# A mixture of experts with a shared expert on one core: the slot map in the second down product, token rows turned four tiles ahead, the last expert's weights split in the expert stage

## The chip, the cores and the metric

One core of a Trainium2 chip. The metric is the time of one execution on the device in microseconds (us); lower is better. Engines: TensorE (PE: matmuls), VectorE (DVE), ScalarE (ACT), GpSimd (POOL) and SyncE (SP, which here only issues DMAs). Each runs its own program and waits on semaphores.

## The reference, cut to what matters

4096 tokens of width H = 512, 8 experts of width M = 256, the best 2 for each token; a shared expert of width 512 for all tokens; the input is added at the end.

```
scores = softmax((x @ wt.T + g @ wg.T) / 2);  topk_w, topk_idx = top_k(scores, 2), weights made to sum to 1
gp = leaky(einsum('th,ehm->etm', x, w_gate));  up = einsum('th,ehm->etm', x, w_up)
y_all = einsum('etm,emh->eth', gp * up, w_down)
y = (y_all[topk_idx, token] * topk_w).sum(1)
p = leaky(x @ sw_gate) * (x @ sw_up) @ sw_down
out = x + y + p
```

## The kernel before, in words

All products are in float32 accuracy by splitting each operand into a high and a low half of 16 bits (three passes: high x high, high x low, low x high). ACT makes the high half (a scaled copy), DVE the low half (the rest).

**Early stage** (`EARLY` = 3 groups of 512 tokens). For each group the shared expert: four gate-ups (`gate_up`, L1109, 24 matmuls each) and a down product (`down`, L1126, 48 matmuls into banks 4 to 7). Beside it DVE does the routing, and ACT and DVE split the experts' weights (`high` L569, `chunk_low` L757), in the order of the tables `HIGH_*` and `LOW_*`. A weight is two chunks: gu(e), gate and up of expert e, and dn(e), its down matrix. `rows_out` (L578, ACT) empties the four banks of the down product. `slot_map` (L1139, 64 narrow matmuls into `ps_map`) gives for each slot of the expert stage the token that goes there; `token_slots` (L941, DVE) stores it. `tile_hots` and `tile_scales` (DVE, L889 to L901) give each tile the scale of its expert.

**Expert stage** (71 tiles of 128 slots, all of one expert each; `turn` on each engine). For tile i, with U = 4 buffers and AHEAD = 3: POOL gathers the 128 token rows (`gather_x`, L468); ACT and DVE split them (`x_high_e` L621, `x_low_e` L936) into one of two buffers `xrow[i % 2]`; SP turns them by a transposing DMA (`turn_x`, L381) into one of four buffers (`xts`, in the arrays `xb` and `htx`); PE does gate and up (L1171, 12 matmuls); ACT and DVE make h from it, with its square, its scale and its two halves (L661 to L671, L984 to L1005); SP turns these (`turn_h`, L386); PE does the down product of tile i (L1185, 6 matmuls) behind the gate-up of tile i + 3; ACT copies its rows out (`y_rows` L677) and SP stores them (`store_y`, L374). The order on ACT for tile i is `gate_out(i)`, `x_high_e(i+3)`, `h_square(i)`, `y_rows(i-3)`, `h_high_e(i)`. `x_high_e(i)` waits until tile i - 2, which used the same `xrow` buffer, has been turned. In four of the tiles SP also loads a quarter of the fourth token group (`load_piece`, L391) into the one buffer `x_piece` (in `htx`); ACT (L699) and DVE (L1017) split it at the end of the next odd tile.

**Late stage** (five groups): shared expert as before, and for each token tile POOL gathers its two expert rows (`turn_y`, L504 and L508), DVE adds them with their weights (`combine`, L1026 and L1029) to the token's row in `z`, loaded by SP (L422); DVE adds the shared expert (`add_p` L932) and SP stores (L434). In the first three of these groups (`WIDE`) the tiles of the early groups, which lie in `acc`, are combined too; their input rows x have been added to `acc` by an accumulating DMA of POOL (`add_x`, L462) in the early stage.

## Time and profile before

| | |
|---|---|
| time, median of 3 runs | 635.66 us (632.86 to 635.75) |
| the profiled execution | 636.72 us, span 634.9 us |
| PE busy | 586.1 us (92%) |
| DVE, ACT, POOL busy | 407.9, 322.3, 182.1 us |
| chain that ended last | PE 41%, DMA 21%, DVE 18%, ACT 9% |

The span goes from the first to the last instruction. Busy is the time in which an engine computes; a share of the span says nothing of which engine is waited for in a stage. The early stage lasts to about 162 us, the expert stage to about 478, the late one to the end.

### The profile page before, as it was taken

Reading aid. Unit: us, or ns where it says so; the run is one execution under the profiler, and the core shown is the slowest. Engines: PE = TensorE matmul, PEld = TensorE weight load, DVE = VectorE, ACT = ScalarE, POOL = GpSimd, SP = SyncE. Lnnn points to the kernel's source line nnn. Section 1 sums busy time; section 2 is a strip of 40 time slices with the busy share of each in tenths; the row PEclk is TensorE's granted clock in tenths of the full one; section 3 lists DMA queues with packets and bytes.
Section 4 is the critical chain, followed back from the end, with each engine's and each line's share of the span. In section 5 each row is a group of like instructions: output and inputs, shape, how many; then the busy total and the mean of one; then the engine's idle time right before and its main releaser. Section 6 shows DMA issues by size and latency. Waiting matters only on the chain.

```text
span 634.9 us, 9965 instructions
## 1 busy us (share of the span) xinstructions
PE 586.1 (92%) x2594; PEld 288.1 (45%) x2594; DVE 407.9 (64%) x895; ACT 322.3 (51%) x603; POOL 182.1 (29%) x259
## 2 busy tenths in 40 slices
PE   6999997599789779999999998999999999999997
PEld 1234635366334324444444443444444646464745
DVE  2688679638765465666666665666534868687745
ACT  3638985516455466666666665666542222222220
POOL 0000011203622122223322232222006756565500
PEclk9999999869789999999999999999999999999999
DMA  8959788864789779998999999999938696969541
GB/s 296 401 199 371 239 297 239 267 164 165 140 206 211 191 200 209 248 228 220 250 213 251 231 227 201 230 205 226 213 97 295 203 325 192 316 192 313 161 153 66
DMA packets 175563, 143.68 MB, mean 226 GB/s; under 512 B 119776, under 2 KB 136160, under 8 KB 175520
## 3 DMA queue, kind: packets, MB, share of 16 engines
q1 hardware_dynamic: 162992, 104.60, 61.9%
q0 software_dynamic: 12528, 38.54, 23.3%
q8 instruction: 22, 0.36, 0.2%
q14 instruction: 21, 0.17, 0.1%
HBM read 88.19 MB, written 27.00 MB: 181 GB/s over the span
## 4 chain that ended last, share of the span: by engine, by line
PE 41%; DMA 21%; DVE 18%; ACT 9%; issue 5%; SPq 5%; DVEq 0%; POOL 0%; ACTq 0%; POOLq 0%
PE bank L1171 18%; PE bank L1109 8%; PE bank L1185 7%; DMA xb<-xb 5%; DMA htx<-xb 5%; PE bank L1126 4%; DVE wexp L757 3%; DMA htx<-in_xT 2%; PE bank L1088 2%; DMA wexp<-in_xT 2%; ACT wexp L552 2%; DMA area<-in_x 2%; DVE gs_t L924 2%; DVE gs_t L922 2%; DMA out_dram<-area 1%
## 5 line engine op out<-in xcount | busy, mean ns | idle before, releaser
L1171 PE MATMUL bank<-wexp,xb 128*128 x432 | 101.5, 386 | 13.8 <-DMA xb<-xb 9.5
L1171 PE MATMUL bank<-wexp,htx 128*128 x420 | 98.0, 384 | 11.2 <-DMA htx<-xb 11.2
L1109 PE MATMUL bank<-htx,swgu 128*128 128x512 f16 x480 | 104.6, 379 | 0.0
L1185 PE MATMUL bank<-wexp,area 128*128 x426 | 103.2, 379 | 0.0
L468 POOL DMA_INDIRECT area<-in_x,idx_e x71 | 73.7, 1038 | 37.3 <-issue 31.6
L1171 PEld LDWEIGHTS bank<-wexp,xb 128*128 128x128 f16 x432 | 41.9, 99 | 69.4 <-issue 22.9
L508 POOL DMA_INDIRECT wexp<-slot_rows,idx_c x64 | 68.2, 1066 | 16.1 <-issue 13.7
L1109 PEld LDWEIGHTS bank<-htx,swgu 128*128 128x128 f16 x480 | 46.6, 98 | 56.8 <-DVE htx L804 0.5
L465 POOL COPY idx_e<-slot_tok 128x1 int32 (+1 forms) x71 | 15.3, 216 | 193.4 <-DVE xb L936 176.0
L1171 PEld LDWEIGHTS bank<-wexp,htx 128*128 128x128 f16 x420 | 40.5, 99 | 64.8 <-issue 19.3
L1109 PE MATMUL bank<-xb,swgu 128*128 128x512 f16 x288 | 65.4, 387 | 1.5 <-DVE gs_t L924 1.1
L936 DVE SCALAR_TENSOR_TENSOR xb<-area,scale,xb 128x512 f16<-128x512 f32 x71 | 52.9, 746 | 20.5 <-ACT xb L621 20.3
L621 ACT ACTIVATE xb<-area,scale 128x512 f16<-128x512 f32 x71 | 50.7, 716 | 28.4 <-DMA xb<-xb 11.8
L1185 PEld LDWEIGHTS bank<-wexp,area 128*128 128x128 f16 x426 | 41.7, 98 | 50.3
L984 DVE SCALAR_TENSOR_TENSOR gs_t<-gs_t 128x256 f32<-128x256 f32 x71 | 30.1, 424 | 45.9 <-ACT gs_t L661 45.9
L1126 PE MATMUL bank<-swd,ht_late 128*128 128x512 f32 x240 | 56.9, 395 | 1.8 <-DVE ht_late L928 1.8
L611 ACT ACTIVATE gs_t<-bank,inv_sh 128x512 f32<-128x512 f32 x32 | 21.9, 684 | 70.0 <-PE bank L1109 70.0
L661 ACT ACTIVATE gs_t<-bank,inv_gu 128x256 f32<-128x256 f32 x71 | 33.5, 472 | 46.6 <-PE bank L1171 46.5
L1005 DVE SCALAR_TENSOR_TENSOR gs_t<-htx,h_scale,gs_t 128x256 f16<-128x256 f32 x71 | 34.4, 485 | 30.3 <-ACT gs_t L671 30.3
L1126 PEld LDWEIGHTS bank<-swd,ht_late 128*128 128x128 f32 x240 | 44.9, 188 | 12.4 <-DVE ht_late L928 2.6
L677 ACT ACTIVATE area<-bank,y_scale 128x512 f32<-128x512 f32 x71 | 47.5, 669 | 1.1 <-PE bank L1185 1.1
L922 DVE SCALAR_TENSOR_TENSOR gs_t<-gs_t 128x512 f32<-128x512 f32 x32 | 22.0, 688 | 36.4 <-ACT gs_t L611 36.4
(154 smaller groups left out, 673.8 us busy)
## 6 DMA issues: line engine op xcount, KB each, us to landing
slot_rows<-area SPq DMA_DIRECT2D x71, 256.0 KB, 2.8
htx<-in_xT SPq DMA_DIRECT2D x6, 1024.0 KB, 7.6
area<-in_w_down SPq DMA_DIRECT2D x10, 512.0 KB, 6.0
area<-in_x SPq DMA_DIRECT2D x20, 256.0 KB, 5.6
out_dram<-area SPq DMA_DIRECT2D x20, 256.0 KB, 4.7
wexp<-in_w_gate SPq DMA_DIRECT2D x9, 512.0 KB, 5.5
wexp<-in_w_up SPq DMA_DIRECT2D x9, 512.0 KB, 7.4
wexp<-in_xT SPq DMA_DIRECT2D x4, 1024.0 KB, 13.7
```

What stands on the lines that cost most here:

```text
L468: nc.gpsimd.indirect_dma_start(out=xg[:, b % 2, :], out_offset=None, in_=x, in_offset=bass.IndirectOffsetOnAxis(ap=idx_e[:, b:b + 1], axis ...
L508: nc.gpsimd.indirect_dma_start(out=yg[:, b, k, :], out_offset=None, in_=slot_rows, in_offset=bass.IndirectOffsetOnAxis(ap=idx_c[:, n:n + 1 ...
L621: A(xrow[:, b % 2, 0, :], xg[:, b % 2, :], C, scale=scale[:, X:X + 1]).then_inc(exhi_ok, 1)
L661: A(ge[:, b % 2, :], ps_gu[b][:, 0:M], C, scale=inv_gu[:, bass.ds(i, 1)]).then_inc(eg_ok, 1)
L677: A(ysb[:, b, :], ps_y[b][:, :], C, scale=y_scale[:, b:b + 1]).then_inc(ey_ok, 1)
L922: V.scalar_tensor_tensor(g, g, SLOPE, g, ALU.mult, ALU.max).then_inc(lg_ok, 1)
L936: V.scalar_tensor_tensor(xrow[:, b % 2, 1, :], xg[:, b % 2, :], scale[:, X:X + 1], xrow[:, b % 2, 0, :], ALU.mult, ALU.subtract).then_inc( ...
L1005: V.scalar_tensor_tensor(hrow[:, b % 2, 1, :], h, h_scale[:, c], hrow[:, b % 2, 0, :], ALU.mult, ALU.subtract).then_inc(ehlo_ok, 1)
L1109: last = mm(ps[b][:, :], swgu[:, which, wp, k, m * P:(m + 1) * P], xhl[:, xp, k, :], start=n == 0, stop=n == 3 * KH - 1)
L1126: last = mm(ps_p[t][:, :], ht[:, hp, m, t * P:(t + 1) * P], swd[:, wp, m, :], start=m == 0 and n == 0, stop=m == KS - 1 and n == 2)
L1171: last = mm(ps_gu[b][:, :], xts[b][:, xp * KH + k, :], w, start=n == 0, stop=n == 3 * KH - 1)
L1185: last = mm(ps_y[b][:, :], hts[:, b, hp * KM + m, :], w, start=n == 0, stop=n == 3 * KM - 1)
```

## The change

1. The slot map's bank is bank 1 (of the gate-ups) instead of bank 4, and PE does it ahead of the last quarter of the second down product; `token_slots` and the scales of the last chunks stand in DVE's list behind that product's gate-ups; `tile_hots` and `tile_scales` too, with another scratch place.
2. gu(7) and dn(7) leave the tables of the early stage. In the expert stage SP loads them in `PIECES` = 6 pieces into `x_piece` (tiles 4 to 14, each even one), ACT and DVE split them; the four pieces of the fourth token group follow in tiles 16 to 22. PE waits for them at tile 32.
3. Token rows are gathered, split and turned `X_AHEAD` = 4 tiles ahead, and SP's order in a tile is `turn_h`, `turn_x`, `store_y`.
4. The early tiles' x is loaded by SP (`x_old`) in the late stage and added by an operation of POOL.
5. Loops over groups and tiles (`Fori`) that were left are written out.

```
-        ps_..., ps_map = bank[6:8], bank[4], bank[5], bank[7], bank[6], bank[4]
+        ps_..., ps_map = bank[6:8], bank[4], bank[5], bank[7], bank[6], bank[1]
-HIGH_DOWN = [[], [dn(2), gu(3), dn(3)], [gu(7), dn(7)]]
+HIGH_DOWN = [[], [dn(2), gu(3), dn(3)], []]
@@ sync
+            def load_last(n):
+                if n:
+                    sp.wait_ge(last_lo_ok, n)
+                if n < KH:
+                    sp.dma_start(x_piece[:, 0:M], w_gate[LAST_E, n * P:(n + 1) * P, :]).then_inc(last_in, 16)
+                    sp.dma_start(x_piece[:, M:2 * M], w_up[LAST_E, n * P:(n + 1) * P, :]).then_inc(last_in, 16)
+                else:
+                    sp.dma_start(x_piece, w_down[LAST_E, (n - KH) * P:(n - KH + 1) * P, :]).then_inc(last_in, 16)
...
                     i = j * U + b
+                    turn_h(i, b)
+                    if i + X_AHEAD < TILES:
+                        turn_x(i + X_AHEAD, b, False)
                     if not (static and i < AHEAD):
                         store_y(i - AHEAD, (b - AHEAD) % U)
-                    if not last:
-                        turn_x(i + AHEAD, (b + AHEAD) % U, static and i + AHEAD < U)
-                    turn_h(i, b)
-                    if static and U <= i < U + 2 * KH and i % 2 == 0:
-                        load_piece((i - U) // 2)
+                    if i in range(U, U + 2 * PIECES, 2):
+                        load_last((i - U) // 2)
+                    if i in range(X_AT, X_AT + 2 * KH, 2):
+                        load_piece((i - X_AT) // 2)
@@ gpsimd
             def add_x(t):
-                pool.wait_ge(p_ok, t + 1)
-                nc.gpsimd.dma_start(acc[:, t, :], x[t * P:(t + 1) * P, :], accum_op=ALU.add).then_inc(x_added, 16)
+                pool.wait_ge(xr_in[t % TPG], 16 * (t // TPG + 1))
+                nc.gpsimd.tensor_tensor(acc[:, t, :], acc[:, t, :], x_old[:, t % TPG, :], ALU.add).then_inc(x_added, 1)
...
+                    turn_y((g - EARLY) * YW + n, n, tiles[n + 1])
+                    if n % 2:
+                        add_x((g - EARLY) * TPG + n // 2)
@@ scalar
-                    if not last:
-                        x_high_e(i + AHEAD, (b + AHEAD) % U, j * 32 + 16 * ((b + AHEAD) // 2 + 1),
-                                 j * 16 + 16 * ((b + AHEAD - 2) // U + 1))
+                    if i + X_AHEAD < TILES:
+                        x_high_e(i + X_AHEAD, b, 16 * ((i + X_AHEAD) // 2 + 1), 16 * ((i + X_AHEAD - 2) // U + 1))
...
+                    if i - 1 in range(U, U + 2 * PIECES, 2):
+                        n = (i - U) // 2
+                        act.wait_ge(last_in, 16 * (n + 1 + min(n + 1, KH)))
+                        A(last_part(n, 0), x_piece, C, scale=last_scale(n)).then_inc(last_hi_ok, 1)
@@ tensor
             def down(g):
...
-                    if m == 0 and early(g) and g == 2:
-                        pe.wait_ge(map_ok, 1)
+                    if m == KS - 1 and early(g) and g == 1:
+                        slot_map()
...
-                pe.wait_ge(p_ok, 2 * TPG)
+                pe.wait_ge(h_ok, 2 * KS)
...
-            pe.wait_ge(lo_ok, CHUNKS)
+            pe.wait_ge(lo_ok, gu(LAST_E))
```

PE, from the second group's gate-ups (`<-xb,swgu`) to the third's down product; `<-wexp` is the slot map. Before:

```order
L1109 MATMUL bank<-xb,swgu 128x512 x96
L1126 MATMUL bank<-swd,ht_early 128x512 x48
L1109 MATMUL bank<-xb,swgu 128x512 x24
L1139 MATMUL bank<-wexp 128x71 x64
L1109 MATMUL bank<-xb,swgu 128x512 x72
```

and in the change:

```order
L1148 MATMUL bank<-xb,swgu 128x512 x96
L1165 MATMUL bank<-swd,ht_early 128x512 x36
L1178 MATMUL bank<-wexp 128x71 x64
L1165 MATMUL bank<-swd,ht_early 128x512 x12
L1148 MATMUL bank<-xb,swgu 128x512 x96
```

The map moved from behind a gate-up to ahead of the last 12 matmuls of the down product.

SP in two tiles of the expert stage, the first an even one with a piece (the DMA into `htx` from an input); transposes into `xb` or `htx` are token rows, into `area` the rows of h. Before:

```order
L374 DMA slot_rows<-area 128x512
L381 DMA_TRANSPOSE xb<-xb 128x8x128
L386 DMA_TRANSPOSE area<-gs_t 128x4x128
L391 DMA htx<-in_xT 128x512
L374 DMA slot_rows<-area 128x512
L381 DMA_TRANSPOSE htx<-xb 128x8x128
```

and in the change:

```order
L402 DMA_TRANSPOSE area<-gs_t 128x4x128
L397 DMA_TRANSPOSE xb<-xb 128x8x128
L390 DMA slot_rows<-area 128x512
L408 DMA htx<-in_w_gate 128x256
L409 DMA htx<-in_w_up 128x256
L402 DMA_TRANSPOSE area<-gs_t 128x4x128
L397 DMA_TRANSPOSE xb<-xb 128x8x128
L390 DMA slot_rows<-area 128x512
```

The rows of h now go first in a tile, the token rows second, the store third and the piece last.

POOL in a wide group of the late stage; the copy makes the indices, the DMAs gather from `slot_rows`. Before, this pair repeats without anything between:

```order
L504 COPY idx_c<-pos 128x2
L508 DMA wexp<-slot_rows,idx_c 128x512 x2
```

and in the change, behind each second pair:

```order
L534 COPY idx_c<-pos 128x2
L538 DMA wexp<-slot_rows,idx_c 128x512 x2
L497 TENSOR_TENSOR acc<-acc,wexp 128x512
L534 COPY idx_c<-pos 128x2
L538 DMA wexp<-slot_rows,idx_c 128x512 x2
```

An addition stands in POOL's order between the second and the third gather of a group, and so on.

## Rows read from the trace of the kernel before

**Rows 1.** Windows: us; busy us (x instructions) by engine; granted clock, DMA share, GB/s

```profile
205.00:247.00 42.00, 31.91 (x143) 13.38 (x144) 22.02 (x68) 22.87 (x53) 9.50 (x17) 1.00 0.86 202
247.00:330.00 83.00, 82.01 (x380) 36.75 (x379) 53.00 (x169) 54.61 (x126) 24.42 (x42) 1.00 1.05 230
```

**Rows 2.** Waits of PE: waiter <- waited for: us in total, times, longest

```profile
PE bank L1171 <- DMA htx<-xb: 11.2, 10, 2.7
PE bank L1171 <- DMA xb<-xb: 9.5, 9, 2.2
```

**Rows 3.** Timeline of PE, 108 to 177: start, us, what, idle before and releaser

```profile
108.31 4.28 PE L1126 MATMUL bank<-swd,ht_early 128*128 128x512 f32 x12 [3.19 <-DVE ht_early L928]
...
125.08 8.81 PE L1139 MATMUL bank<-wexp 128*128 128x71 f16 x64 [6.93 <-ACT acc L578]
...
166.29 7.78 PE L1171 MATMUL bank<-wexp,xb 128*128 x24 [4.06 <-issue]
176.73 7.04 PE L1171 MATMUL bank<-wexp,htx 128*128 x24 [2.66 <-DMA htx<-xb]
```

**Rows 4.** Timeline of PE in the expert stage, 205 to 220

```profile
205.78 2.76 PE L1171 MATMUL bank<-wexp,xb 128*128 x12 [0.97 <-DMA xb<-xb]
...
210.62 2.76 PE L1171 MATMUL bank<-wexp,htx 128*128 x12 [0.78 <-DMA htx<-xb]
...
216.84 2.76 PE L1171 MATMUL bank<-wexp,htx 128*128 x12 [2.16 <-DMA htx<-xb]
```

**Rows 5.** Timeline of DVE, early stage

```profile
106.12 0.75 DVE L924 SCALAR_TENSOR_TENSOR gs_t<-bank,inv_sh,gs_t 128x512 f32<-128x512 f32 x1
...
163.85 1.28 DVE L757 SCALAR_TENSOR_TENSOR wexp<-area,scale,wexp 128x1024 f16<-128x1024 f32 x1
```

**Rows 6.** Timeline of DVE, expert stage: the low half of h

```profile
201.31 0.48 DVE L1005 SCALAR_TENSOR_TENSOR gs_t<-htx,h_scale,gs_t 128x256 f16<-128x256 f32 x1 [0.45 <-ACT gs_t L671]
...
212.04 0.48 DVE L1005 SCALAR_TENSOR_TENSOR gs_t<-htx,h_scale,gs_t 128x256 f16<-128x256 f32 x1 [0.44 <-ACT gs_t L671]
...
245.84 0.48 DVE L1005 SCALAR_TENSOR_TENSOR gs_t<-htx,h_scale,gs_t 128x256 f16<-128x256 f32 x1 [0.39 <-ACT gs_t L671]
```

**Rows 7.** Timeline of SP's issues, expert stage: start, us in the queue

```profile
201.27 1.31 SPq L381 DMA_TRANSPOSE xb<-xb  x1
202.69 1.20 SPq L386 DMA_TRANSPOSE area<-gs_t  x1
203.94 0.57 SPq L391 DMA_DIRECT2D htx<-in_xT  x1
...
205.13 1.53 SPq L381 DMA_TRANSPOSE htx<-xb  x1
...
211.57 0.32 SPq L374 DMA_DIRECT2D slot_rows<-area  x1
212.00 2.30 SPq L381 DMA_TRANSPOSE htx<-xb  x1
...
237.13 1.32 SPq L381 DMA_TRANSPOSE xb<-xb  x1
```

**Rows 8.** Timeline of ACT, expert stage: a piece, and token rows

```profile
208.06 0.72 ACT L699 ACTIVATE htx<-htx,scale 128x512 f16<-128x512 f32 x1 [3.89 <-DMA htx<-in_xT]
...
243.43 0.72 ACT L621 ACTIVATE xb<-area,scale 128x512 f16<-128x512 f32 x1 [1.96 <-DMA xb<-xb]
```

**Rows 9.** Late stage: timelines of POOL and DVE, a group of the page, a DMA issue row

```profile
521.57 0.47 POOL L504 COPY idx_c<-pos 128x2 int32 x1 [5.10 <-DVE area L1029]
...
553.10 0.75 DVE L1026 SCALAR_TENSOR_TENSOR area<-wexp,wts,area 128x512 f32<-128x512 f32 x1 [4.29 <-DMA area<-in_x]
...
L508 POOL DMA_INDIRECT wexp<-slot_rows,idx_c x64 | 68.2, 1066 | 16.1 <-issue 13.7
...
wexp<-slot_rows,idx_c POOLq DMA_INDIRECT x64, 4.5
```

**Rows 10.** Windows, as rows 1, of the slot map

```profile
125.00:134.00 9.00, 8.92 (x65) 8.79 (x66) 5.59 (x5) 3.98 (x4) 2.29 (x3) 0.50 1.03 249
```

More of the change, by code:

```diff
@@ L304, in chunk_parts, with last_part, last_scale @@
             return st, gu_part(e, 0), gu_part(e, 1)
+        def last_part(n, part):
+            if n < KH:
+                return gu_part(LAST_E, part)[:, n * 2 * M:(n + 1) * 2 * M]
+            return dn_part(LAST_E, part)[:, (n - KH) * H:(n - KH + 1) * H]
+        def last_scale(n):
+            c = gu(LAST_E) if n < KH else dn(LAST_E)
+            return scale[:, c:c + 1]
         @block.sync
@@ L368, in _ @@
             load_x(2)
-            for n in range(gu(2), CHUNKS):
+            for n in range(gu(2), gu(LAST_E)):
                 load_chunk(n)
@@ L407, in _ @@
             turn_x(2, 2, True)
+            turn_x(3, 3, True)
             for j in range(TURNS - 1):
@@ L419, in late @@
                         sp.wait_ge(exlo_ok, TILES)
-                    if first and t == TPG // 2:
-                        sp.wait_ge(ey_mm, TILES)
                     sp.dma_start(z[:, t, :], x[bass.ds((g * TPG + t) * P, P), :]).then_inc(z_in[t], 16)
+                    if first_old is not None:
+                        if first and t == 0:
+                            sp.wait_ge(ey_mm, TILES)
+                        if not first:
+                            sp.wait_ge(x_added, first_old + t - TPG + 1)
+                        o = first_old + t
+                        sp.dma_start(x_old[:, t, :], x[o * P:(o + 1) * P, :]).then_inc(xr_in[t], 16)
                 if not last:
@@ L436, in _ @@
             late(EARLY, first=True, first_old=0, q0=0)
-            with sp.Fori(EARLY + 1, EARLY + WIDE) as g:
+            for g in range(EARLY + 1, EARLY + WIDE):
                 late(g, first_old=g * TPG - TPG * EARLY, q0=g * YW - YW * EARLY)
@@ L479, in _ @@
             sums(FIRST_SUM, CHUNKS)
-            for t in range(2 * TPG):
-                add_x(t)
             pool.wait_ge(map_ok, 1)
@@ L491, in _ @@
                 turn_x(b, b)
-                add_x(2 * TPG + 2 * b - 4)
-                add_x(2 * TPG + 2 * b - 3)
-            with pool.Fori(1, TURNS - 1) as j:
-                for b in range(U):
-                    turn_x(j * U + b, b)
+            for i in range(U, TILES - LAST):
+                turn_x(i, i % U)
             for b in range(LAST - 1):
@@ L716, in _ @@
                 h_high(EARLY * KS + m, m, ht_late)
-            with act.Fori(EARLY + 1, NG) as g:
+            for g in range(EARLY + 1, NG):
                 x_high(g)
@@ L975, in _, with expert_h @@
                     chunk_low(n)
-            tile_hots()
-            tile_scales(1)
-            tile_scales(0)
+                    if n == dn(1):
+                        token_slots()
+                        chunk_scales(FIRST_SUM, CHUNKS, 4)
+                if g == 1:
+                    tile_hots()
+                    tile_scales(1)
+                    tile_scales(0)
             dve.wait_ge(tiles_ok, 1)
-            def expert_h(i, b, first, last=False):
+            def expert_h(i, b, first):
                 g, h = ge[:, b % 2, :], he[:, b % 2, :]
@@ L989, in expert_h @@
                                        ).then_inc(eh_ok, 1)
-                if not last:
-                    x_low_e(i + AHEAD, (b + AHEAD) % U)
+                if i + X_AHEAD < TILES:
+                    x_low_e(i + X_AHEAD, b)
                 c = slice(b, b + 1)
@@ L1021, in _, with combine @@
                 dve.wait_ge(ey_ok, i - AHEAD)
-                expert_h(i, b, False, last=True)
-            def combine(rows, c, q, b, turns):
+                expert_h(i, b, False)
+            def combine(rows, c, q, b, turns, old=False):
+                if old:
+                    dve.wait_ge(x_added, c + 1)
                 dve.wait_ge(yg_in[b], turns * 32)
@@ L1049, in late @@
                             row = acc[:, bass.ds(first_old + t, 1), :].rearrange("p o h -> p (o h)")
-                            combine(row, first_old + t, q, n % YB, turns)
+                            combine(row, first_old + t, q, n % YB, turns, old=True)
                         n += 1
@@ L1054, in late @@
                     add_p(z[:, t, :], g, t)
-            dve.wait_ge(x_added, 16 * EARLY * TPG)
             late(EARLY, 0, first_old=0)
-            with dve.Fori(EARLY + 1, EARLY + WIDE) as g:
+            for g in range(EARLY + 1, EARLY + WIDE):
                 late(g, g * YW - YW * EARLY, first_old=g * TPG - TPG * EARLY)
@@ L1222, in _ @@
             down(EARLY)
-            with pe.Fori(EARLY + 1, NG) as g:
+            for g in range(EARLY + 1, NG):
                 for m in range(KS):
```

61 lines of the change are left out of this document (35 added, 26 removed).

## The prediction

> **What bounds the kernel now.** I read the windows of the expert stage first, then TensorE's (PE's) waits, then its timeline around each wait, and last what SyncE (SP), ScalarE (ACT) and VectorE (DVE) did at the same moments. In the window 247 to 330 PE is busy 82.01 of 83 us with 380 matmuls at the full clock [rows 1]. A tile is 18 matmuls, so 82.01/(380/18) = 3.885 us a tile: that is PE's own rate, and where it holds nothing else matters. In 205 to 247 PE is busy 31.91 of 42 us [rows 1], so 10.1 us are lost. The waits say to what: 11.2 + 9.5 us in the expert stage for DMAs that write the turned token rows (`htx<-xb`, `xb<-xb`) [rows 2]. About 10.1 lie in 205 to 247 and 2.66 ahead of tile 2 [rows 3], which leaves some 7.8 us spread over the remaining 220 us. Earlier there are 3.19 us ahead of the last quarter of the second down product, 6.93 ahead of the slot map and 4.06 ahead of the first expert tile [rows 3]. The 24 matmuls behind that last one take 7.78 us, where 12 take 2.76 later [rows 3, 4].
>
> **The slot map.** Before, PE finishes the second down product, does a gate-up and then waits until ACT has emptied all four accumulators (bank 4 is one of them), and ACT is late because it waits for a weight. With the map in bank 1 it needs only the h of that group, which DVE has at 106.12 + 0.75 = 106.87 [rows 5]; PE stood idle from 105.12 to 108.31 there anyway. So the 8.81 us map begins at 106.9, and of 6.93 + 3.19 us of idling about 1.8 stays: 8.3 us saved. `token_slots` on DVE now stands behind the split of dn(1). It delays that list by a microsecond or two, and the tile scales (five operations, some 4 us) stand there too. DVE then runs close to what PE needs (h of the ninth and tenth gate-up), which may give back a microsecond.
>
> **The last weights.** Before, PE's first expert tile waits for all splits, and DVE's second-last ends at 163.85, with one of 1.28 us behind it and the tile scales behind that [rows 5]; PE starts at 166.29. Two splits (gu(7), dn(7)) and the scales leave this place, so PE starts as soon as tile 0's rows are turned: the 4.06 us wait goes, and with the 8.3 the first tile starts 12.4 us earlier. Tile 2 no longer waits on the scales (2.66 us), and part of the slow matmuls should go. I take 3 us more: **-15.5 us** at tile 3. Bounds: -8 (only the slot map) and -20.
>
> The split returns in the expert stage as six pieces ahead of the four of the late token group. What a piece costs is in the trace. ACT takes a piece at the end of an odd tile and stands until it has landed; everything of the next tile queues behind it, on ACT and on DVE. The cycle is closed: the low half of h is done at 201.31 + 0.48 = 201.79 [rows 6], the piece is issued at 203.94 [rows 7] and used at 208.06 [rows 8], 4.12 us later, and the next low half of the same parity is done at 212.04 + 0.48 = 212.52 [rows 6], 4.46 us after that. That is 10.73 us from low half to low half, for a pair of tiles, where PE needs 7.77. In the changed order SP waits for the low half first. Then it issues turn_h (1.20 us), turn_x (1.31), store_y (0.33) and only then the piece, with 0.1 us between issues: 3.2 us from low half to piece, before it was 2.15. The cycle becomes 3.2 + 4.12 + 4.46 = 11.8 us. The four gate/up pieces are two DMAs, 0.6 us more: 12.4. Ten pieces: 4 x 12.4 + 6 x 11.8 = 120.4 us for 20 tiles. Before, the same 20 tiles took 4 x 10.7 + 12 x 3.885 = 89.4. **+31.0 us.** Nothing hides this, since the engine that waits is the one that PE's next inputs come from. Bounds: +17 (six more pieces at the old loss of 2.9) and +40.
>
> **Four tiles ahead.** This seems to give PE 3.9 us of slack on every turned tile. But rows are split into two halves of `xrow`, so ACT's first operation on tile i+4 waits until tile i+2 has been turned, and on ACT and DVE it stands ahead of tile i's h. So there is a loop over two tiles: low half of h(i-2) -> turn_h issue -> turn_x(i+2) issue -> landing -> ACT on rows i+4 -> low half of h(i) -> turn_h. Before, turn_x(i+3) hung on store_y(i-3), which waits for an earlier operation of ACT, and not on the low half. Its price: turn_h 1.20, gaps 0.2, landing, and 243.43 to 245.84 + 0.48 = 2.89 us from the row operation to the low half [rows 6, 8]. The landing: turns issued at 201.27, 205.13 and 212.00 [rows 7] released PE at 205.78, 210.62 and 216.84 [rows 4], so 4.5, 5.5 and 4.8 us with 0.13 of start: 4.8 mean. One issued at 237.13 took 6.2 [rows 7, 8]. Sum: 1.20 + 0.2 + 4.8 + 2.89 = 9.1 us for two tiles, 4.53 a tile, against 3.885. The loop binds from a landing of 3.5 us on; none of the four is that short. For tiles 24 to 66 (43): 43 x 4.53 = 194.8, against 43 x 3.885 + 7.8 = 174.9 before. **+19.9 us.** Bounds: landing 4.0 gives 4.15 a tile and +3.5; 5.5 gives 4.9 and +36.
>
> **The late stage.** Twelve accumulating DMAs of POOL become twelve loads on SP and twelve additions on POOL, ahead of the combine that needs them. An addition of 128x512 was not run on POOL here. DVE's two-input operation on that shape takes 0.75 us [rows 5, 9], POOL's index copy 0.47 [rows 9]; I take 1.2 and keep 0.5 to 2. The Trainium skill (GPSIMD Engine Reference, Elementwise — side-by-side cycle accounting) gives 4497 ns for such an add over 2048 elements, so an estimate of 1.1 us by that page; the sum would not move. More than the addition costs its place: POOL's add for old tile 0 waits for that load, and gathers 2 and 3 are queued behind it. Before, POOL was through with those and idle for 5.10 us before 521.57, while DVE waited 4.29 for the next group's rows at 553.10 [rows 9]. Now gathers 2 and 3 start when the rows have landed: 1.2 + two pairs at 2 x 1.07 us and their landing of 4.5 [rows 9] end about 3 us behind the point where DVE wants them, in two groups, and a little in the first. **+7 us** (0 to 13).
>
> **Sum.** The profiled execution is 636.7 (span 634.9), 1 us over the runs' median of 635.66. 636.7 - 15.5 + 31.0 + 19.9 + 7 = 679.1. The start of the x loop in tiles 0 to 3 costs some, and the last four tiles, without a turn, give some back; PE's buffers of three to four tiles absorb 2 or so. I say **676 us**.
>
> **Rivals.**
> (a) Forecast, pieces and x loop both bind: 676, own range 655 to 697, chance 0.58.
> (b) The x loop doesn't bind, because DMAs that are less crowded land in under 3.5 us; pieces cost as above. 679.1 - 19.9 - 7.8 = 651. For it: SP has less to do at a slower pace. Against: the landings of [rows 4, 7] are from the slow stretch already. 0.16.
> (c) The other side: the lead of four tiles absorbs the pieces too, since PE has a tile more in hand, and they cost what four cost before. 636.7 - 15.5 - 7.8 + 7 = 620. It decides if ACT's cycle with a piece is under 7.8 us, that is if a piece lands 4 us sooner after the low half; the order on SP makes it later. 0.10, with weaker mixtures.
> (d) PE's clock falls in the pieces' stretch. It was 0.50 in 125 to 134, behind the 6.93 us wait [rows 10], but 1.00 in 205 to 247 with 10.1 us of short idling [rows 1]. At the half clock a tile is 7.77 us, over the 6.0 of the ACT cycle: up to 20 x 1.75 = +35, 713; half of it 696. Idle time per tile would be twice that of 205 to 247. The Trainium skill (TensorE: Matmul & The Clock Gate, HAM oscillation — how this bites in real kernels) says that a stream broken over and over by DMA waits falls back to half rate; the trace agrees for one long wait only. 0.12.
> (e) Small: the changes cancel, 633 to 639, 0.04.
>
> **Numbers.** 3 us (0.5%) is about what a measurement of this kernel tells from no change. Faster: (c), 0.10. Same 0.04. Slower 0.86. The range must take in (b) at 651 and the lower half of (d): 648 to 702.
>
> **What would show it.** Right: the slot map right at 107 with no wait behind it; the first expert tile near 154; ACT waiting 4 us or more for `htx` ten times, each pair of tiles about 12 us; afterwards a period of 9 us for two tiles, ACT's row operation released by the DMA that turned rows two tiles earlier; DVE waiting in the late stage for gathers or for POOL. Wrong: PE at 3.9 us a tile behind the last piece, or the pieces' pairs under 9 us. A landing of turn_x under 4 us behind turn_h would break my term of +19.9.

## The result and the profile after

The changed kernel takes 680.61 us (median of 4 runs, 676.56 to 685.5) against 635.68 (632.86 to 635.75): a ratio of 1.072, 95% interval 1.064 to 1.080. It is 7% slower. Some executions of any kernel run in a slower state; every ratio with its interval compares fast ones alone, while the medians and ranges of the experiments take in all. The profiled execution took 685.5 us, the longest of the four. The page of the kernel after, its span and the busy time of each engine:

```profile
span 683.7 us, 9660 instructions
PE 600.6 (88%) x2594; PEld 290.7 (43%) x2594; DVE 413.4 (60%) x899; ACT 318.2 (47%) x607; POOL 184.2 (27%) x259
```

Busy time hardly tells it. What tells it is when DVE is through with the low half of h of certain tiles, since this stands on every cycle of the expert stage. Here are these rows of the kernel after, for tiles 4, 24, 66 and 70 (start, length, then what DVE waited for just before):

```profile
180.49 0.48 DVE L1037 SCALAR_TENSOR_TENSOR gs_t<-htx,h_scale,gs_t 128x256 f16<-128x256 f32 x1 [0.39 <-ACT gs_t L699]
...
305.03 0.48 DVE L1037 SCALAR_TENSOR_TENSOR gs_t<-htx,h_scale,gs_t 128x256 f16<-128x256 f32 x1 [0.45 <-ACT gs_t L699]
...
483.05 0.48 DVE L1037 SCALAR_TENSOR_TENSOR gs_t<-htx,h_scale,gs_t 128x256 f16<-128x256 f32 x1 [0.39 <-ACT gs_t L699]
...
495.21 0.48 DVE L1037 SCALAR_TENSOR_TENSOR gs_t<-htx,h_scale,gs_t 128x256 f16<-128x256 f32 x1 [0.45 <-ACT gs_t L699]
```

The same four operations of the kernel before:

```profile
190.84 0.48 DVE L1005 SCALAR_TENSOR_TENSOR gs_t<-htx,h_scale,gs_t 128x256 f16<-128x256 f32 x1 [0.45 <-ACT gs_t L671]
...
282.13 0.48 DVE L1005 SCALAR_TENSOR_TENSOR gs_t<-htx,h_scale,gs_t 128x256 f16<-128x256 f32 x1 [0.39 <-ACT gs_t L671]
...
453.39 0.48 DVE L1005 SCALAR_TENSOR_TENSOR gs_t<-htx,h_scale,gs_t 128x256 f16<-128x256 f32 x1 [0.45 <-ACT gs_t L671]
...
468.93 0.48 DVE L1005 SCALAR_TENSOR_TENSOR gs_t<-htx,h_scale,gs_t 128x256 f16<-128x256 f32 x1 [0.45 <-ACT gs_t L671]
```

Their ends cut the span of any version into five stretches. The last column names what lies in each:

| stretch | before | after | difference | what is in it |
|---|---|---|---|---|
| to tile 4 | 191.3 | 181.0 | -10.3 | early stage, start of the x loop |
| tile 4 to 24 | 91.3 | 124.5 | +33.2 | the ten pieces |
| tile 24 to 66 | 171.3 | 178.0 | +6.7 | x loop alone |
| tile 66 to 70 | 15.5 | 12.2 | -3.3 | no turned x any more |
| tile 70 to the end | 165.5 | 188.0 | +22.5 | late stage |
| span | 634.9 | 683.7 | +48.8 | |

Each column is one trace, and traces vary in code that is the same. The third quarter of the second down product starts at 102.08 in before and at 104.49 in the kernel of experiment 4, which differs from before only later on; in after it starts at 104.35. And the x loop alone took 171.3 us in before, but 167.5 and 165.3 in two kernels (experiments 5 and 4) that have nothing changed in it.

**The start.** PE's timeline of the kernel after, around the slot map and at the first expert tiles, to be read beside [rows 3] (x64 is the map, L1212 and L1226 the experts' products):

```profile
104.35 3.06 PE L1165 MATMUL bank<-swd,ht_early 128*128 128x512 f32 x12 [0.27 <-DVE ht_early L959]
109.29 8.92 PE L1178 MATMUL bank<-wexp 128*128 128x71 f16 x64 [1.88 <-DVE gs_t L955]
...
156.09 5.60 PE L1212 MATMUL bank<-wexp,xb 128*128 x24 [0.97 <-DMA xb<-xb]
163.27 5.35 PE L1212 MATMUL bank<-wexp,htx 128*128 x24 [1.58 <-DMA htx<-xb]
```

The map waits 1.88 us instead of 6.93 and the first expert tile 0.97 instead of 4.06. Four tiles' gate-ups are through at 168.6.

**The pieces.** ACT's waits in the kernel after, over the whole span (for what, total us, times, longest us); the first two are for turned token rows, the last three the pieces:

```profile
ACT xb L649 <- DMA xb<-xb: 37.0, 21, 4.2
ACT xb L649 <- DMA htx<-xb: 32.7, 17, 4.0
ACT htx L730 <- DMA htx<-in_xT: 23.4, 4, 7.4
...
ACT wexp L726 <- DMA htx<-in_w_up: 19.3, 4, 5.6
...
ACT wexp L726 <- DMA htx<-in_w_down: 11.0, 2, 5.8
```

Ten waits, 53.7 us in all. PE's waits have changed their name. Before, PE waited for turned token rows [rows 2]; now for turned h (`gs_t`), the last link behind ACT and DVE:

```profile
PE bank L1226 <- DMA area<-gs_t: 42.2, 27, 2.9
PE bank L1165 <- DVE ht_late L959: 14.3, 4, 4.8
...
PE bank L1212 <- DMA htx<-xb: 4.4, 4, 1.6
...
PE bank L1212 <- DMA xb<-xb: 2.8, 3, 1.3
```

One cycle in full, on SP's queue (issue start, length). A low half ends at 242.72:

```profile
242.81 1.20 SPq L402 DMA_TRANSPOSE area<-gs_t  x1
244.12 1.24 SPq L397 DMA_TRANSPOSE htx<-xb  x1
245.41 0.57 SPq L390 DMA_DIRECT2D slot_rows<-area  x1
246.03 0.42 SPq L411 DMA_DIRECT2D htx<-in_w_down  x1
...
254.83 1.20 SPq L402 DMA_TRANSPOSE area<-gs_t  x1
```

The piece is issued 3.3 us behind the low half; ACT has it at 250.28, and the low half of two tiles later is done at 254.74: 12.0 us for a pair of tiles. ACT's row for that piece, and the longest such wait:

```profile
250.28 0.72 ACT L726 ACTIVATE wexp<-htx,scale 128x512 f16<-128x512 f32 x1 [5.19 <-DMA htx<-in_w_down]
...
264.51 0.72 ACT L730 ACTIVATE htx<-htx,scale 128x512 f16<-128x512 f32 x1 [7.40 <-DMA htx<-in_xT]
```

**The late stage.** POOL in the kernel after, the first and the third addition of the first group and the first of the second, answering to [rows 9]:

```profile
520.54 1.28 POOL L497 TENSOR_TENSOR acc<-acc,wexp 128x512 f32<-128x512 f32 x1 [9.70 <-issue]
...
534.67 1.27 POOL L497 TENSOR_TENSOR acc<-acc,wexp 128x512 f32<-128x512 f32 x1
...
558.72 1.27 POOL L497 TENSOR_TENSOR acc<-acc,wexp 128x512 f32<-128x512 f32 x1 [8.47 <-DMA wexp<-in_x]
```

"issue" means that nothing the profile shows held the engine; still POOL stood 9.70 us in front of its first addition. DVE and PE pay for it:

```profile
521.86 0.75 DVE L1066 SCALAR_TENSOR_TENSOR acc<-wexp,wts,acc 128x512 f32<-128x512 f32 x1 [6.73 <-POOL acc L497]
...
534.64 1.87 DVE L959 TENSOR_TENSOR ht_late<-gs_t,ht_late 128x512 fp32r<-128x512 f32 x1 [0.70 <-ACT ht_late L643]
...
542.75 1.97 DVE L1069 SCALAR_TENSOR_TENSOR area<-wexp,wts,area 128x512 f32<-128x512 f32 x1
```

```profile
526.23 5.49 PE L1165 MATMUL bank<-swd,ht_late 128*128 128x512 f32 x12 [3.10 <-DVE ht_late L959]
536.56 5.49 PE L1165 MATMUL bank<-swd,ht_late 128*128 128x512 f32 x12 [4.84 <-DVE ht_late L959]
```

Those 12 matmuls take 5.49 us after each such wait, where 12 of the same kind take 3.06 in the early rows above. The granted clock over the first of them is half of what it is elsewhere (columns as in [rows 1]):

```profile
526.20:531.70 5.50, 5.47 (x12) 3.81 (x12) 2.19 (x3) 0.00 (x0) 4.71 (x7) 0.50 0.68 202
```

**The clock.** Windows of the kernel after: the pieces, the x loop alone, the late stage (us; PE, PEld, DVE, ACT, POOL busy; granted clock; DMA share; GB/s):

```profile
181.00:305.00 124.00, 89.96 (x377) 35.34 (x375) 55.24 (x169) 56.12 (x130) 22.65 (x40) 0.96 0.77 173
305.00:483.00 178.00, 163.60 (x743) 70.35 (x742) 103.95 (x336) 107.07 (x253) 46.65 (x81) 1.00 1.00 215
496.00:683.00 187.00, 168.49 (x725) 96.60 (x723) 119.69 (x160) 36.99 (x58) 97.07 (x107) 0.94 0.63 209
```

With 34 of 124 us idle in the pieces' stretch, the clock there is 0.96 on average. The late stage of the kernel before, for comparison with the last row:

```profile
469.00:634.00 165.00, 160.76 (x729) 92.20 (x727) 111.63 (x161) 37.48 (x59) 79.56 (x95) 1.00 0.66 217
```

PE is busy 7.7 us longer there after the change with as many matmuls, at a clock of 0.94 and not 1.00, and idle 14.3 us longer (18.5 against 4.2).

### The profile page after: what moved, and what is told of

The parts are those of the page before. It is cut to its first block, busy times and chain, and to the rows that moved or that the text cites. A ratio compares the mean times of both kernels' runs of the same rounds, so it can differ in the third digit from the quotient of the medians.

```text
span 683.7 us, 9660 instructions
## 1 busy us (share of the span) xinstructions
PE 600.6 (88%) x2594; PEld 290.7 (43%) x2594; DVE 413.4 (60%) x899; ACT 318.2 (47%) x607; POOL 184.2 (27%) x259
## 4 chain that ended last, share of the span: by engine, by line
DMA 21%; PE 19%; DVE 16%; SPq 11%; POOL 11%; ACT 11%; issue 10%; DVEq 0%; POOLq 0%; ACTq 0%
POOL wexp L538 8%; SPq L402 6%; PE bank L1148 6%; DMA xb<-xb 6%; DMA htx<-xb 6%; DMA htx<-in_xT 4%; PE bank L1127 4%; PE bank L1165 4%; SPq L397 3%; DVE xb L967 2%; DVE wexp L789 2%; DMA htx<-in_w_up 2%; ACT gs_t L699 2%; ACT xb L649 2%; DVE gs_t L1037 2%
## 5 line engine op out<-in xcount | busy, mean ns | idle before, releaser
L1226 PE MATMUL bank<-wexp,area 128*128 x426 | 105.6, 385 | 42.3 <-DMA area<-gs_t 42.2
L1212 PE MATMUL bank<-wexp,xb 128*128 x432 | 100.6, 383 | 4.6 <-DMA xb<-xb 2.8
L1212 PE MATMUL bank<-wexp,htx 128*128 x420 | 98.0, 384 | 5.7 <-DMA htx<-xb 4.4
L500 POOL COPY idx_e<-slot_tok 128x1 int32<-128x1 int32 x71 | 14.3, 201 | 279.1 <-DVE xb L967 250.2
L1226 PEld LDWEIGHTS bank<-wexp,area 128*128 128x128 f16 x426 | 39.5, 98 | 100.6 <-issue 58.9
L1165 PE MATMUL bank<-swd,ht_late 128*128 128x512 f32 x240 | 64.9, 432 | 14.3 <-DVE ht_late L959 14.3
L503 POOL DMA_INDIRECT area<-in_x,idx_e x71 | 69.7, 982 | 16.7 <-POOL idx_e L500 10.8
L1212 PEld LDWEIGHTS bank<-wexp,xb 128*128 128x128 f16 x432 | 41.2, 99 | 60.1 <-issue 15.0
L1212 PEld LDWEIGHTS bank<-wexp,htx 128*128 128x128 f16 x420 | 40.4, 99 | 60.0 <-issue 15.6
L1148 PE MATMUL bank<-xb,swgu 128*128 128x512 f16 x288 | 63.2, 379 | 1.5 <-DVE gs_t L955 1.1
L1165 PEld LDWEIGHTS bank<-swd,ht_late 128*128 128x128 f32 x240 | 49.7, 209 | 27.6 <-DVE ht_late L959 16.3
L643 ACT ACTIVATE ht_late<-gs_t 128x512 fp32r<-128x512 f32 x20 | 12.6, 629 | 75.6 <-DVE gs_t L955 75.6
L1148 PEld LDWEIGHTS bank<-xb,swgu 128*128 128x128 f16 x288 | 27.7, 98 | 35.9 <-DVE gs_t L955 2.1
L693 ACT ACTIVATE gs_t<-htx 128x256 f32<-128x256 f32 x71 | 28.9, 407 | 20.3 <-DVE htx L1020 20.2
```

Source lines behind the costliest of these rows:

```text
L503: nc.gpsimd.indirect_dma_start(out=xg[:, b % 2, :], out_offset=None, in_=x, in_offset=bass.IndirectOffsetOnAxis(ap=idx_e[:, b:b + 1], axis ...
L693: A(ge[:, b % 2, :], he[:, b % 2, :], ACT.Square, accum_out=h_sq[:, b:b + 1]).then_inc(hsq_ok, 1)
L1148: last = mm(ps[b][:, :], swgu[:, which, wp, k, m * P:(m + 1) * P], xhl[:, xp, k, :], start=n == 0, stop=n == 3 * KH - 1)
L1165: last = mm(ps_p[t][:, :], ht[:, hp, m, t * P:(t + 1) * P], swd[:, wp, m, :], start=m == 0 and n == 0, stop=m == KS - 1 and n == 2)
L1212: last = mm(ps_gu[b][:, :], xts[b][:, xp * KH + k, :], w, start=n == 0, stop=n == 3 * KH - 1)
L1226: last = mm(ps_y[b][:, :], hts[:, b, hp * KM + m, :], w, start=n == 0, stop=n == 3 * KM - 1)
```

## The experiments

Each kernel differs from the changed kernel ("after"), or from the one before, by the diff shown, cut to the lines that matter. The runs of before that the ratios take had medians of 634.4 to 635.8. Stretches are cut as in the table above, from one trace for each kernel.

**1. The additions of the late stage as DMAs, as before.**

```
-                pool.wait_ge(xr_in[t % TPG], 16 * (t // TPG + 1))
-                nc.gpsimd.tensor_tensor(acc[:, t, :], acc[:, t, :], x_old[:, t % TPG, :], ALU.add)
+                pool.wait_ge(p_ok, t + 1)
+                nc.gpsimd.dma_start(acc[:, t, :], x[t * P:(t + 1) * P, :], accum_op=ALU.add)
...
             sums(FIRST_SUM, CHUNKS)
+            for t in range(2 * TPG):
+                add_x(t)
...
                 turn_x(b, b)
+                add_x(2 * TPG + 2 * b - 4)
+                add_x(2 * TPG + 2 * b - 3)
```

They are issued at their old places: eight ahead of the expert stage, four behind the first gathers.

> The changed kernel, but with the early tiles' x added as before: twelve accumulating DMAs of POOL in the early stage, no x_old loads, no additions of POOL in the late stage. Theory: the late part (from the last expert tile's h to the end: 165.5 us before, 188.0 after) is longer by 22.5 us because of POOL's additions, their place and their first use; then this kernel takes 681 - 22 = 659 us (655 to 662) and its late part 165 to 167. Rival 1: only the 7 us of my prediction's term hang on the additions: about 673. Rival 2: the late part is longer since loops are written out or since the stores of the expert stage end later: 676 or more.

665.98 us (661.93 to 667.74), ratio 1.048 [1.037, 1.058], a little above what I expected. The late stretch fell from 188.0 to 162.7, so that term is +22.5 to +25 and not +7, and written-out loops have no part in it. But the start came 9 us later (tile 4 at 190.1, not 181.0). PE's timeline of this kernel shows it:

```profile
160.53 2.76 PE L1208 MATMUL bank<-wexp,xb 128*128 x12 [1.31 <-DMA xb<-xb]
172.50 8.29 PE L1208 MATMUL bank<-wexp,htx 128*128 x24 [9.21 <-DMA htx<-xb]
```

The accumulating DMAs stand among the first gathers on POOL, and the third tile's rows come 9.21 us late. So moving the additions away earned 9 us at the start, which no step of mine had named, and cost 25 at the end. The four behind the first gathers are what costs the 9 us: experiment 12 has the eight ahead of the expert stage and not these four, and tile 4 is at 181.0 there, as in after.

**2. One tiny addition on POOL long before.**

```
             sums(FIRST_SUM, CHUNKS)
+            pool.wait_ge(cst_in, 48)
+            nc.gpsimd.tensor_tensor(warm[:, :], cst[:, 0:2], cst[:, 2:4], ALU.add)
```

> The changed kernel with one more operation: POOL adds two columns (128x2) right behind its last sums, some 50 us before it has anything else to do. Theory: the 9.70 us that POOL stands ahead of its first addition in the late stage is code that it loads for that kind of operation, once; taken early it is hidden, so the late part is shorter by 7 to 10 us and the kernel takes 671 to 674 us. Rival: POOL waits there for x_old to land (its queue of loads is deep at that point): no change, 678 to 683, and the 9.7 us stay in the late stage.

679.19 us (675.51 to 681.78), 1.069 [1.058, 1.079]. POOL's rows of this kernel, the tiny addition and the first one of the late stage:

```profile
104.44 1.60 POOL L517 TENSOR_TENSOR warm<-cst 128x2 f32<-128x2 f32 x1 [8.97 <-issue]
...
513.59 1.27 POOL L498 TENSOR_TENSOR acc<-acc,wexp 128x512 f32<-128x512 f32 x1
```

The wait went with the first tensor operation of this kind, even at 128x2, and did not come back: it is paid once. It isn't a wait for `x_old`, which was the rival. Why POOL stands there, no run shows. The late stretch is 8.5 us shorter (179.5). The median fell by only 1.4 us, less than expected and less than runs of one kernel differ; in the profiled run the stretches ahead of tile 70 took 2.8 us longer than in after's. The 8.5 us are shown for the stretch, not for the whole.

**3. The piece issued first in its tile.**

```
                     i = j * U + b
+                    if i in range(U, U + 2 * PIECES, 2):
+                        load_last((i - U) // 2)
+                    if i in range(X_AT, X_AT + 2 * KH, 2):
+                        load_piece((i - X_AT) // 2)
                     turn_h(i, b)
...
-                    if i in range(U, U + 2 * PIECES, 2):
-                        load_last((i - U) // 2)
-                    if i in range(X_AT, X_AT + 2 * KH, 2):
-                        load_piece((i - X_AT) // 2)
```

> The changed kernel with SP's order in a tile piece, turn_h, turn_x, store_y instead of turn_h, turn_x, store_y, piece. Each piece is then issued as soon as the one before it has been split, some 7 us before ACT wants it, instead of 3.2 us behind the low half of h. Theory: the pieces' price (33 us over tiles 4 to 24) is ACT standing until the piece has landed; it goes, and the kernel takes 648 to 654 us, ACT's waits for htx pieces near 0. Rival 1: the price is the work itself or the turned rows' loop over two tiles: 672 or more with ACT's waits for pieces gone. Rival 2: the piece delays the turns behind it in SP's queue and takes back half: 660 to 668.

644.44 us (642.31 to 649.19), 1.014 [1.005, 1.023]: 36 us less than after, from the order of two lines. Tile 4 to 24 fell from 124.5 to 88.6. The piece's buffer is free before the low half is done (at 247.26 against 250.21 in the rows below), so SP need not stand in `turn_h`'s wait ahead of it. What ACT waits for pieces in all fell from 53.7 us to 2.4. SP and ACT of this kernel, one piece; the low half is done after the piece is out:

```profile
249.76 0.42 SPq L418 DMA_DIRECT2D htx<-in_xT  x1
250.31 1.20 SPq L402 DMA_TRANSPOSE area<-gs_t  x1
```

```profile
254.44 0.72 ACT L730 ACTIVATE htx<-htx,scale 128x512 f16<-128x512 f32 x1 [0.84 <-DMA htx<-in_xT]
```

**4. The same in the kernel before, alone.** In SP's `turn`, `load_piece` moved from the end of the tile to its start.

```
+                    if static and U <= i < U + 2 * KH and i % 2 == 0:
+                        load_piece((i - U) // 2)
                     if not (static and i < AHEAD):
                         store_y(i - AHEAD, (b - AHEAD) % U)
...
-                    if static and U <= i < U + 2 * KH and i % 2 == 0:
-                        load_piece((i - U) // 2)
```

> The kernel before with one edit: in a tile, SP issues the piece ahead of store_y, turn_x and turn_h. Theory: the 10.1 us that PE loses in 205 to 247 are ACT waiting for four pieces; the stretch from the low half of tile 4 to that of 24 falls from 91.3 to about 80, and the time to 625 (623 to 628). Rival: the piece only moves the wait, since it goes ahead of turn_x in SP's queue: 632 or more.

627.64 us (625.61 to 631.99), 0.990 [0.982, 0.997]. The time is as expected, but tile 4 to 24 took 85.8 instead of 91.3, half of the fall that I expected. Another 6.0 us lie in tiles 24 to 66 (165.3), which the edit doesn't touch.

**5. The slot map's part alone, in the kernel before.**

```
-                    if s == 2 * KS + 1:
-                        token_slots()
-                        chunk_scales(FIRST_SUM, CHUNKS, 4)
...
+                    if n == dn(1):
+                        token_slots()
+                        chunk_scales(FIRST_SUM, CHUNKS, 4)
...
+                    if m == KS - 1 and early(g) and g == 1:
+                        slot_map()
```

> The kernel before with the slot map's part alone: bank 1, in the second down product ahead of its last quarter, token_slots behind the split of dn(1). Theory: of PE's 6.93 + 3.19 us of idle time 1.9 stays, and as the splits behind it are ready in time the gain reaches the end: 636 - 8 = 628 us (626 to 630). Rival: the splits of gu(7), dn(7) and the tile scales set the start of the expert stage, and take back half or more: 632 to 636.

628.85 us (626.83 to 632.66, 10 runs), 0.991 [0.987, 0.995], which is 5.6 us. The map waits 1.88 us here too, and the first expert tile starts at 159.95, against 166.29 before and 156.09 in after.

**6. Four tiles ahead with the new order on SP, in the kernel before.**

```
-                    if not (static and i < AHEAD):
-                        store_y(i - AHEAD, (b - AHEAD) % U)
-                    if not last:
-                        turn_x(i + AHEAD, (b + AHEAD) % U, static and i + AHEAD < U)
                     turn_h(i, b)
+                    if i + X_AHEAD < TILES:
+                        turn_x(i + X_AHEAD, b, False)
+                    if not (static and i < AHEAD):
+                        store_y(i - AHEAD, (b - AHEAD) % U)
```

> The kernel before with one part of the change alone: token rows gathered, split and turned four tiles ahead, and SP's order turn_h, turn_x, store_y, piece. Theory of my prediction (a loop over two tiles through turn_h and turn_x of 9.1 us): the 43 tiles behind the pieces take 195 us instead of 175, the four pieces 1 us more each, so 655 us or more. Theory after the changed kernel's trace, in which turn_x lands 3.5 us after its issue and not 4.8: the loop is as long as PE's two tiles (7.8 us), the tiles behind cost 3 us more, the pieces 4, the first tiles some: 638 to 645. Rival, that of the change's idea: the lead takes away PE's waits of 7.8 us and the kernel is faster: 628 to 633.

656.66 us (653.04 to 659.56), 1.030 [1.021, 1.040]: 6.9 us at the start, 9.5 in tiles 4 to 24 (four pieces), 9.0 in 24 to 66, less 4.4 in the rest. My prediction's theory had said 655 or more, but with 20 us in the x loop, so that its total came right here by luck too.

**7. The same lead with the old order on SP.** `store_y`, then `turn_x(i + 4)`, then `turn_h`.

> The kernel before with rows four tiles ahead and SP's order kept (store_y, turn_x, turn_h, piece). With e5_x4_alone (656.7) it splits that part into lead and order. Theory: the order costs some 12 us in the tail and 1 us a piece, the lead itself gives 5: 636 to 642, as the start of the stage is some 5 us later with either. Rival: the lead costs (rows compete for the two halves of xrow and the gathers): 650 or more.

635.9 us (629.32 to 643.16, 10 runs), 0.996 [0.991, 1.001]. All of the 20 us of experiment 6 belong to the order. The lead by itself does nothing that shows in the time. Tile 24 to 66 took 166.6, which is 4.7 less than in before's trace and no less than in experiments 4 and 5, which have no such lead: a gain by it isn't shown. Counted from the third quarter of the second down product, the start is 1.7 us longer than before, and 5.9 in experiment 6.

**8. The old order on SP in the kernel after.**

```
-                    turn_h(i, b)
-                    if i + X_AHEAD < TILES:
-                        turn_x(i + X_AHEAD, b, False)
                     if not (static and i < AHEAD):
                         store_y(i - AHEAD, (b - AHEAD) % U)
+                    if i + X_AHEAD < TILES:
+                        turn_x(i + X_AHEAD, b, False)
+                    turn_h(i, b)
```

> The changed kernel with SP's order of before in a tile: store_y, turn_x (of tile i+4), turn_h, piece. Theory: a piece is then issued 2.15 us behind the low half of h and not 3.2, so ten pieces cost 10 us less; turn_x does not hang on the low half any more, but lands later since the store is ahead of it (5 us against 3.5), so the tiles behind gain little. 668 to 672 us, the stretch from the low half of tile 4 to that of 24 about 114 us instead of 124.5. Rival: the order is all that costs, and all of the pieces' 33 us goes: 648. Rival: the order doesn't matter: 678 or more.

671.44 us (661.92 to 676.92), 1.057 [1.048, 1.067]; the ratio rests on two of four executions, 661.92 and 670.65. Tile 4 to 24 fell to 111.9, as the cycle says. Tile 24 to 66 fell to 165.5, by 12.5 us, more than I expected: the x loop does bind in the new order. This trace is of the fastest of its executions and after's of its slowest, so the stretches differ by more in all (23.6 us) than the times do (9 to 14). But the other traces bear the loop's part out. Tile 24 to 66 took 175.2 to 180.3 us in the six kernels with the new order and no accumulating DMAs in the stretch (after, experiments 1, 2, 3, 6 and 12), and 165.3 to 171.3 in five with the old one (before, experiments 4, 5, 7 and 8). Experiment 11, also with the old order, is outside of this with 183.7; its trace is of its longest execution, 647.35 us.

**9. Pieces first, and the additions as DMAs spread over the expert stage.**

```
             for i in range(U, TILES - LAST):
                 turn_x(i, i % U)
+                if i in range(ADD_AT, ADD_AT + 2 * EARLY * TPG, 2):
+                    add_x((i - ADD_AT) // 2)
```

> The changed kernel with pieces issued first in a tile, and with x of the early tiles added by POOL's accumulating DMAs, one in each second tile from 26 on (late_old had them around the start of the expert stage, where four of them stood between the first gathers). Theory: the parts add up. 680.6 - 36 (load first) - 23 to 25 (late stage) = 620 to 622 us, and the start of the expert stage keeps its 10 us over the kernel before. Rival: the accumulating DMAs disturb turns or gathers in the expert stage, whose queues are full: 628 or more. Rival: with the pieces gone from ACT's path another loop shows: tail above 180 us.

642.5 us (637.77 to 646.47, 10 runs), 1.011 [1.007, 1.015]: a miss by 20 us. Start (178.2) and end (162.9) are as hoped, but tile 24 to 66 took 194.6. ACT in this kernel, held by one turn that was issued at 301.68, 6.1 us before:

```profile
307.75 0.72 ACT L645 ACTIVATE xb<-area,scale 128x512 f16<-128x512 f32 x1 [4.73 <-DMA htx<-xb]
```

One accumulating DMA was issued at 300.28. Twelve of them cost 16.3 us against experiment 3's 178.3, some 1.4 us each.

**10. The same with the old order on SP.** Experiment 9 with the three calls ordered as in 8, the piece ahead of them.

> The same as e9_spread, with store_y, turn_x, turn_h behind the piece. It tells what the order of turn_h ahead of turn_x is worth when nothing else holds the stage. Theory: turn_x no longer hangs on the low half of h and has a tile more of lead, so ACT's waits for turned rows (92 us in load_first) fall under 20 and PE's waits in the tail go: 4 to 8 us faster than e9_spread. Rival: turn_x lands later behind the store, and it is the same within 2 us or slower.

647.14 us (640.83 to 651.47), 1.013 [1.000, 1.027]; tile 24 to 66 took 197.5. The order that gains 12.5 us in experiment 8 gains nothing beside accumulating DMAs.

**11 and 12. The parts that paid, together.** Pieces first, eight additions as DMAs ahead of the expert stage and four in the first late group:

```
             sums(FIRST_SUM, CHUNKS)
+            for t in range(2 * TPG):
+                add_x(t)
...
-                    if n % 2:
-                        add_x((g - EARLY) * TPG + n // 2)
+                    if g == EARLY and n % 2:
+                        add_x(2 * TPG + n // 2)
```

Experiment 11 has the order `store_y`, `turn_x`, `turn_h`; experiment 12 the new one.

> Slot map and last weights as in the change, four tiles ahead, in a tile the piece first and then store_y, turn_x, turn_h; x of the early tiles by POOL's accumulating DMAs: eight in the early stage as before the change, the last four in the late stage between gathers, none in the expert stage. Theory, parts from the runs so far: low half of tile 4 at 177, 24 at 267, 66 at 433 (the tail of 165.5 us of old_order), 70 at 448, late stage 165: span 612, time 613 to 616. Rival: the tail of old_order was short because the pieces' stretch left PE's buffers full, or the early additions delay the start again as in late_old (9 us): 622 or more.

634.3 us, but from 613.42 to 647.35 over six executions, too far apart for an interval. One execution met the expectation. The result is inconclusive.

> The same as e11_best but turn_h, turn_x, store_y behind the piece. Theory: turn_h ahead of turn_x ties turn_x to the low half of h; the tail is 178 us instead of 165.5, so 10 to 13 us more than e11_best: 624 to 628. Rival: e9 and e10 differed by 4 us the other way, so the order matters little once pieces are out of the way: within 3 us of e11_best.

624.12 us (620.14 to 624.58), 0.980 [0.973, 0.988]: 12 us faster than before and 56 faster than after. Its windows over the pieces and over the x loop:

```profile
180.00:270.00 90.00, 84.20 (x382) 35.77 (x381) 59.43 (x178) 60.21 (x136) 24.28 (x42) 1.00 1.11 244
270.00:444.00 174.00, 162.99 (x745) 71.07 (x744) 102.59 (x333) 105.78 (x248) 46.17 (x80) 1.00 1.01 219
```

PE idles 5.8 of 90 us beside the same ten pieces, where in after it idled 34 of 124. Whether the old order would be faster here, as experiment 8 suggests, stays open with experiment 11.

## Why the prediction was right, and where it was so by luck

I said 676 (648 to 702), with the sum at 679.1; it is 680.61. The term of the pieces held, that of the start was 5 us too good, and the other two, by the table, were 13 us too much and 16 too little and cancelled. That the total came so near is luck. The profiled execution, against which the stretches are cut, lies 4.9 us above its median; against it the sum was 6.4 us too low (48.8 us of span were added, where the terms gave 42.4).

- **Slot map and start: -15.5 forecast.** The slot map's gain held: 6.93 us of waiting became 1.88, and experiment 5 measured the part alone as 5.6 us in the time (634.4 to 628.85) and 6.3 at the first expert tile, against 8.3. The rest of the change brings the first tile another 3.9 us, where the forecast had 4.06. The map began at 109.29 rather than 106.9 and the first tile at 156.09 rather than 154, but after's trace was 2.3 us late already ahead of the map, no more than traces of the same code differ by. Counted from there, tile 4 is 12.6 us earlier and not 10.3. What is missing from the 15.5 includes the x loop, which works from the first tiles: the order costs 4.2 us up to tile 4 between experiments 6 and 7, and 1.7 between after and experiment 8, both counted from there. The forecast named that cost without pricing it. The removal of POOL's accumulating DMAs from the first gathers, worth 9 us (experiment 1), was not in it at all. Here too two omissions met.
- **Pieces: +31.0 forecast, +33.2 measured.** This step was right in size and in cause (forecast 120.4 against 89.4 us, measured 124.5 against 91.3). The pair shown took 12.0 us where the cycle gave 11.8. The three parts of the cycle were 3.3 (forecast 3.2), 4.25 (4.12) and 4.46 (4.46). Experiment 3 took the issue out of the chain behind the low half and 35.9 us went; experiment 8 shortened it and 12.6 went. Rival (c), that the lead absorbs the pieces, is excluded by the +33.2, and what these two took away confirms the cause. My condition for it, "if a piece lands 4 us sooner after the low half", is just what experiment 3 brings about.
- **Four tiles ahead: +19.9 forecast, +6.7 measured.** The step that failed is the landing of 4.8 us, taken from rows in which the turn stood behind a store of 256 KB. In tiles 24 to 66 of the kernel after, 34 turns of x released a waiting ACT, on average 3.89 us after their issue began (2.83 to 6.52). Two turns on SP, and the operations of ACT that they released:

```profile
382.80 1.24 SPq L397 DMA_TRANSPOSE htx<-xb  x1
...
390.04 1.24 SPq L397 DMA_TRANSPOSE xb<-xb  x1
```

```profile
385.75 0.72 ACT L649 ACTIVATE xb<-area,scale 128x512 f16<-128x512 f32 x1 [1.62 <-DMA htx<-xb]
...
395.43 0.72 ACT L649 ACTIVATE xb<-area,scale 128x512 f16<-128x512 f32 x1 [3.15 <-DMA xb<-xb]
```

  The first landed after 2.95 us and the other after 5.39. With 3.89 the loop is 1.20 + 0.2 + 3.89 + 2.89 = 8.18 us for two tiles, and 178.0/42 x 2 = 8.48 was measured; PE alone needs 7.77. What is over may come of this: a short landing can't be banked, because PE sets the pace then, and a long one is paid in full. No run separates it. The mechanism stands, at half the size: the loop forecast 190.3 us for these 42 tiles (the prediction counted 43), PE's pace is 163.2, and 178.0 was measured. Experiment 8 measures it directly: 12.5 us of this stretch go with the order. The difference to before shows less, since before's own trace is long there: against the 167.5 and 165.3 of experiments 5 and 4 it is 10.5 to 12.7. Rival (b), that the loop doesn't bind and gives back 7.8, is excluded by this and by experiments 7 and 8.

  The kept traces also tell why the turns land sooner. Time from issue to landing of these turns (least, median, most) in the x loop of after (305 to 483 us), with the turn of h in front of them, and below it in that of experiment 8 (289.4 to 454.9), with the store in front:

```profile
DMA to landing us min/median/max: 2.7/3.5/6.4
```

```profile
DMA to landing us min/median/max: 2.7/4.9/7.0
```

  Less traffic isn't the reason. In tiles 4 to 24 of experiment 8 the DMAs moved 190 GB/s and the median was 4.9 us too, while in those of experiment 12, with the turn of h in front, they moved 245 GB/s and it was 3.8. It goes with the order on SP; whether the store in front or something else in the order does it isn't separated.
- **Late stage: +7 forecast, +22.5 measured, 25 in experiment 1.** The step that failed is "1.2 us plus held gathers". The addition itself was well sized: 1.27 to 1.31 us. The Trainium skill (GPSIMD Engine Reference, Elementwise — side-by-side cycle accounting) led to an estimate of 1.1 and the measured rows decide. Missing were three things: 9.70 us of POOL before its first tensor operation, of which experiment 2 puts 8.5 on the late stretch; DVE's operations beside an addition, which take 1.87 and 1.97 us instead of 0.69 and 0.75; and PE's half clock behind the waits that follow, with 7.7 us more of busy PE than before. The held gathers, which I did name, are there: POOL waits 8.47 us for the old rows in the next group, and 7.6 in the one behind. What each of these beyond the first is worth was not separated.
- **The clock (rival d).** False as a large cost: 0.96 in the pieces' stretch in spite of 34 us of idling. It fell there three times for some 3.4 us. The Trainium skill (TensorE: Matmul & The Clock Gate, HAM oscillation — how this bites in real kernels) tells of a kernel in which every wait for a DMA put the clock back to half. Here it didn't come to that: PE's waits in this stretch were at most 2.93 us, and the clock fell behind three of them (2.93, 2.90 and 2.62 us) but not behind two others as long (2.88 and 2.57 us). In the late stage it fell behind waits of 3.10 and 4.84 us, as the 5.49 us rows show.
- **Tiles 66 to 70: -3.3**, named ("give some back") and not priced.

## What to carry to other kernels

A load that is issued behind a semaphore wait which it doesn't need itself inherits that wait: where one engine issues its DMAs in the order of its list, issue first what depends on the least, and check each added load against the closed cycle of its consumer (issue, landing, use, next issue). When a step moves to an engine that has not run that kind of operation, look for its first use and for what it does to the engine beside it, not only for its duration. And when a total comes out right, compare the terms stretch by stretch before trusting the reasons.

## What the runs showed of the hardware

- POOL stood 8.97 to 10.19 us in front of its first tensor-tensor operation (after and experiments 2, 3 and 8), with nothing in the profile to release it, whether that came at 104 or at 520 us and at 128x2 or 128x512; the later ones had no such wait.
- A DVE operation over 128x512 f32 took 1.87 and 1.97 us where POOL ran an addition of the same shape at the same time, against 0.69 and 0.75 alone.
- Twelve accumulating DMAs of 256 KB spread over the expert stage made it 16.3 us longer, though the DMA share from 300 to 400 us was 1.03 beside 1.02 in experiment 3; turns of token rows that released ACT in it landed after up to 7.6 us. The mean was 4.63 us, against 3.94 in experiment 3.
- A transposing DMA of token rows on SP landed 3.5 us after its issue at the median where the turn of h was issued in front of it, and 4.9 where the store of 256 KB was (after and experiment 8, tiles 24 to 66).
